# The input weight's square root moved from ScalarE to GpSimd as a power of one half, with the prelude and first block reordered

## The diff under test

The square root leaves ScalarE. VectorE now forms 0.25 - 0.25 a² with an extra pass, and GpSimd raises it to the power of one half in four pieces of 128x256, one for each pair and chunk, against a column of 0.5 read with a stride of zero. On TensorE the first projection goes ahead of the low-rank products and the third projection's second pair ahead of those of the last two weights. Which low-rank products ScalarE copies out of the accumulators changes (3, 2, 4, 5 in place of 3, 4, 5), and the copy of weight 2's high part goes behind the first block's squares and norms. VectorE interleaves scans and products by chunk, prepares whole weights after the second norm's statistics, and runs the chain of small operations for the state and its row in one go in the first block. The first tokens are loaded ahead of the vectors.

```diff
@@ -81,2 +81,3 @@
 NEARLY = 2
+COPIED = (3, 2, 4, 5)
 BY_POOL = (4, 5)
@@ -139,3 +140,3 @@
         LORA = sb("LORA", [P, 2, 2, D])
-        LO = [sb(f"LO{i}", [P, KC, D]) for i in range(3, NLIN)]
+        LO = {i: sb(f"LO{i}", [P, KC, D]) for i in COPIED}
         QI = [sb(f"QI{i}", [P, KC, D], I32) for i in range(NLIN)]
@@ -187,3 +188,3 @@
         ones = sb("ones", [P, 2 * LOW_ROW])
-        quarter = sb("quarter", [P, 1])
+        half = sb("half", [P, 1])
         identr = sb("identr", [P, P], F32R)
@@ -280,3 +281,3 @@
 
-            return (XB[:], flat3(T[:, 0]), flat3(T[:, 1]), flat3(B[0]), flat3(B[1]), XB[:])[i]
+            return (XB[:], flat3(T[:, 0]), flat3(T[:, 1]), flat3(B[0]), flat3(B[1]), flat3(T[:, 1]))[i]
 
@@ -314,4 +315,4 @@
 
-            sy.dma_start(vec[:], vec_d).then_inc(ld["vec"], 16)
             pair(0)
+            sy.dma_start(vec[:], vec_d).then_inc(ld["vec"], 16)
             sy.dma_start(WFOLD[:], wfold_d).then_inc(ld["fold"], 16)
@@ -376,3 +377,3 @@
                     elif i == NLIN - 1:
-                        pe.wait_ge(wf_done, 1)
+                        pe.wait_ge(lo_copied, COPIED.index(2) + 1)
                 for c in range(KC):
@@ -397,3 +398,3 @@
                     elif r == LN2:
-                        pe.wait_ge(lo_copied, 2)
+                        pe.wait_ge(lo_copied, COPIED.index(4) + 1)
                     elif r == LN3:
@@ -477,3 +478,3 @@
                 elif (use, b, j) == (0, 0, 1):
-                    pe.wait_ge((lru_done, lo_copied)[i], (1, 3)[i])
+                    pe.wait_ge((lru_done, wf_done)[i], 1)
                 elif b == 0:
@@ -542,3 +543,4 @@
                                 if use == 0:
-                                    pe.wait_ge(wf_done, 3)
+                                    pe.wait_ge(wf_done, 2)
+                                    pe.wait_ge(lo_copied, len(COPIED))
                                 else:
@@ -669,13 +671,12 @@
             gate_x(1)
-            lora(range(NLO))
             project1(0)
             project1(1)
-            lora((NLO,))
+            lora(range(NLO))
             fold_lru(0, 0)
             project3(0)
-            fold_lru(0, 1)
             project3(1)
-            fold_lru(1, 0)
+            lora(range(NLO, NLIN))
+            fold_lru(0, 1)
             turn_norm(LN2, 0)
-            lora((NLIN - 1,))
+            fold_lru(1, 0)
 
@@ -777,7 +778,2 @@
 
-            def input_weight(j):
-
-                act.wait_ge(aa_done, j + 1)
-                act.activation(GW[j][:], GW[j][:], ACT.Sqrt, scale=-0.25, bias=quarter[:]).then_inc(w_done, 1)
-
             def gelu_branch(j):
@@ -818,3 +814,3 @@
                 act.wait_ge(lora_mm, i + 1)
-                act.activation(LO[i - 3][:], lora_bank(i), ACT.Identity).then_inc(lo_copied, 1)
+                act.activation(LO[i][:], lora_bank(i), ACT.Identity).then_inc(lo_copied, 1)
 
@@ -846,4 +842,2 @@
             decay(1)
-            for j in range(NPAIR):
-                input_weight(j)
             act.wait_ge(gam_ready, 1)
@@ -851,6 +845,9 @@
                 gelu_branch(j)
-            lora_copy(3)
-            lora_copy(4)
+            for i in COPIED[:2]:
+                lora_copy(i)
+            for i in BY_POOL:
+                dequant(i)
             ln_squares(LN2, 0)
-            dequant(4)
+            for i in COPIED[2:]:
+                lora_copy(i)
             for c in range(KC):
@@ -858,5 +855,2 @@
             ln_squares(LN2, 1)
-            lora_copy(5)
-            dequant(5)
-            weight_high(2)
             act.wait_ge(bias_sum, 1)
@@ -868,5 +862,6 @@
                         if (use, b, j) == (0, 0, 0):
-                            for i in range(TPP):
-                                h_start_high(LN2, 1, i)
-                                ff_norms(use, b, j, (i,))
+                            ff_norms(use, b, j)
+                            weight_high(2)
+                            for c in range(KC):
+                                h_start_high(LN2, 1, c)
                         else:
@@ -912,2 +907,3 @@
             pool.memset(ones[:], 1.0)
+            pool.memset(half[:], 0.5)
             pool.memset(lrow[:].bitcast(F32), 0.0).then_inc(id_zero, 1)
@@ -988,2 +984,9 @@
 
+            def input_weight(j):
+
+                root = bass.AP(half, 0, [*half[:].ap[:1], [0, PT]])
+                pool.wait_ge(aa_done, j + 1)
+                for c in range(KC):
+                    pool.tensor_tensor(GW[j][:, c], GW[j][:, c], root, ALU.pow).then_inc(w_done, 1)
+
             for j in range(NPAIR):
@@ -991,6 +994,8 @@
             reduce_angles()
-            ln_rstds(LN2, 0)
+            for j in range(NPAIR):
+                input_weight(j)
             scale_weight(4)
-            ln_rstds(LN2, 1)
+            ln_rstds(LN2, 0)
             scale_weight(5)
+            ln_rstds(LN2, 1)
 
@@ -1207,7 +1212,7 @@
                 factor = 1.0 if i in BY_POOL else 1.0 / 7.5
-                if i < 3:
-                    dve.wait_ge(lora_mm, i + 1)
+                if i in COPIED:
+                    dve.wait_ge(lo_copied, COPIED.index(i) + 1)
                 else:
-                    dve.wait_ge(lo_copied, i - 2)
-                added = lora_bank(i) if i < 3 else LO[i - 3][:]
+                    dve.wait_ge(lora_mm, i + 1)
+                added = LO[i][:] if i in COPIED else lora_bank(i)
                 if i % 2:
@@ -1264,3 +1269,4 @@
                 dve.wait_ge(a_done, j + 1)
-                dve.tensor_tensor(GW[j][:], GA[j][:], GA[j][:], ALU.mult).then_inc(aa_done, 1)
+                link(dve.tensor_tensor(GW[j][:], GA[j][:], GA[j][:], ALU.mult))
+                dve.tensor_scalar(GW[j][:], GW[j][:], -0.25, 0.25, ALU.mult, ALU.add).then_inc(aa_done, 1)
 
@@ -1268,3 +1274,3 @@
 
-                dve.wait_ge(w_done, j + 1)
+                dve.wait_ge(w_done, KC * j + c + 1)
                 dve.wait_ge(u_done, j + 1)
@@ -1343,3 +1349,2 @@
             dve.memset(SQ[:, 0, 0:P], 0.0).then_inc(warm_set, 1)
-            dve.memset(quarter[:], 0.25)
             dve.memset(root_eps[:], math.sqrt(EPS))
@@ -1360,2 +1365,4 @@
             ln_norms(LN1, 1)
+            dve.wait_ge(bconv_mm, 1)
+            dve.tensor_tensor(bconv[:], B[1][:, 0:KC], vec[:, V_CONVB * KC:(V_CONVB + 1) * KC], ALU.add).then_inc(bconv_done, 1)
             for _ in range(NS):
@@ -1363,4 +1370,2 @@
                 beside(decay_chain, 1)
-            dve.wait_ge(bconv_mm, 1)
-            dve.tensor_tensor(bconv[:], B[1][:, 0:KC], vec[:, V_CONVB * KC:(V_CONVB + 1) * KC], ALU.add).then_inc(bconv_done, 1)
             dve.wait_ge(bconv_done, 1)
@@ -1369,4 +1374,5 @@
             scale_b(0)
-            gated(0)
             scale_b(1)
+            scale_weight(0)
+            gated(0)
             decay_squared(0)
@@ -1374,3 +1380,2 @@
             dve.tensor_copy(identr[:], ident[:])
-            scale_weight(0)
             chains(6)
@@ -1378,29 +1383,30 @@
             decay_squared(1)
-            whole_weight(0)
-            for c in range(KC):
-                gated_input(0, c)
-            for c in range(KC):
-                scan(0, c)
+            gated_input(0, 0)
+            scan(0, 0)
+            gated_input(0, 1)
+            scan(0, 1)
+            scale_weight(1)
             gated_input(1, 0)
-            for c in range(KC):
-                product(0, c)
+            product(0, 0)
             gated_input(1, 1)
+            product(0, 1)
             scan(1, 0)
-            add_to_x(a_tiles, (p3_mm, 0), 0, 0, (0,))
             scan(1, 1)
-            add_to_x(a_tiles, (p3_mm, 0), 0, 0, (1,))
-            ln_stats(LN2, 0)
+            add_to_x(a_tiles, (p3_mm, 0), 0, 0, (0,))
             for c in range(KC):
                 product(1, c)
-            scale_weight(1)
+            add_to_x(a_tiles, (p3_mm, 0), 0, 0, (1,))
+            ln_stats(LN2, 0)
+            scale_weight(2)
+            add_to_x(a_tiles, (p3_mm, 0), 0, 1, (0,))
             ln_norms(LN2, 0)
-            add_to_x(a_tiles, (p3_mm, 0), 0, 1)
+            add_to_x(a_tiles, (p3_mm, 0), 0, 1, (1,))
             ln_stats(LN2, 1)
-            whole_weight(1)
+            whole_weight(0)
             ln_norms(LN2, 1)
-            scale_weight(2)
+            whole_weight(1)
             whole_weight(2)
             scale_weight(3)
-            lru_weight()
             whole_weight(3)
+            lru_weight()
             dve.wait_ge(bias_sum, 1)
@@ -1412,3 +1418,2 @@
                     ln_stats(LN3, 0, (i,))
-                    beside(state_chain, 2 if i == 0 else NS)
 
@@ -1431,5 +1436,6 @@
                     whole_weight(4 + j)
-                beside(lru_chain, (0, 4, 8, 8, NS, 0)[2 * b + j])
-                if (b, j) == (2, 0):
-                    beside(state_chain, 2)
+                if (b, j) == (0, 0):
+                    beside(lru_chain, NS)
+                if (b, j) == (0, 1):
+                    beside(state_chain, NS)
 
```

(64 more changed lines are left out.)

## The program it belongs to

```python
def rglru(xc):                                   # in the first update
    r = sigmoid(xc @ Wa.T + ba)
    i = sigmoid(xc @ Wx.T + bx)
    a = exp(-8.0 * softplus(-Lam) * r)
    g = sqrt(1.0 - a * a) * (i * xc)             # the square root of this study
    h = a * h + g                                # scan over the 512 tokens
def attn_a(x):
    x1 = gelu(x @ Wp1.T + bp1)
    x2 = relu((x @ Wp2.T + bp2) @ conv_w.T + conv_b)
    return (x1 * rglru(x2)) @ Wp3.T + bp3
def ffn(x):                                      # three blocks of two layers
    h = x
    for blk in range(3):
        y = gelu(layernorm(qlora(h, 2 * blk)) * gamma + beta)
        h = qlora(y, 2 * blk + 1) + h
    return h                                     # qlora: (q / 7.5 - 1) * scale, plus la, lb, plus bias
x = x + attn_a(layernorm(x)); x = x + ffn(layernorm(x))
x = x + attn_b(layernorm(x)); x = x + ffn(layernorm(x))
```

## Baseline

| | |
|---|---|
| time, median of 3 runs | 121.58 us (121.07 to 123.13) |
| the profiled execution's own time | 121.51 us |
| its span, slowest core | 119.7 us (the cores: 116.5 to 119.7) |
| mean granted TensorE clock of that core | 0.957 of full speed |
| busy: PE / DVE / ACT / POOL | 107.5 / 82.4 / 67.8 / 42.3 us |
| share of the chain that ended last: PE / DVE / ACT / DMA / POOL | 65% / 11% / 6% / 6% / 5% |
| DMA moved | 8.68 MB, nearly all within the first 30 us |

### Its profile

How to read it: one execution, slowest core, us unless ns; L and a number is a source line. 1 busy time by engine, 2 the same in 40 slices (tenths; PEclk the granted TensorE clock), 3 DMA queues, 4 the chain that set the end, 5 groups by cost and what they waited for, 6 DMA issues and landing times.

```text
span 119.7 us, 1992 instructions; the slowest of 8 cores (116.5 to 119.7 us)
## 1 busy us (share of the span) xinstructions
PE 107.5 (90%) x642; PEld 91.9 (77%) x642; DVE 82.4 (69%) x296; ACT 67.8 (57%) x176; POOL 42.3 (35%) x88
## 2 busy tenths in 40 slices
PE   6938999998999999479999697899899999999990
PEld 6937988877768878268988586795777899999790
DVE  1966815099997848960848999983855878778361
ACT  4000413679593353685889596824349877878710
POOL 6432176000000917453475271901336134421400
PEclk9997559999999999967999999999999999999999
DMA  1799999997000000000000000000000000000112
GB/s 11 131 316 363 308 266 368 308 337 268 17 0 0 0 0 3 8 0 0 3 0 0 0 5 0 0 0 0 0 0 0 5 0 3 0 0 5 41 45 90
DMA packets 3998, 8.68 MB, mean 73 GB/s; under 512 B 586, under 2 KB 1108, under 8 KB 3732
## 3 DMA queue, kind: packets, MB, share of 16 engines
q1 hardware_dynamic: 3988, 8.56, 22.8%
HBM read 8.03 MB, written 0.52 MB: 71 GB/s over the span
## 4 chain that ended last, share of the span: by engine, by line
PE 65%; DVE 11%; ACT 6%; DMA 6%; POOL 5%; issue 3%; SPq 1%; POOLq 0%; DVEq 0%
DMA WFOLD<-w_fold 6%; PE XA L619 4%; PE A L351 4%; PE T L548 4%; PE A L363 4%; POOL rstd L940 3%; PE BB L573 3%; PE BB L561 3%; PE A L469 3%; PE T L351 3%; PE BB L351 3%; PE BB L577 2%; PE BB L634 2%; PE BB L415 2%; DVE small L1079 2%
## 5 line engine op out<-in xcount | busy, mean ns | idle before, releaser
L940 POOL TENSOR_TENSOR rstd<-ss,mhalf 128x1 f32<-128x1 f32 x24 | 14.6, 623 | 27.6 <-ACT SQ L807 27.5
L934 POOL TENSOR_TENSOR rstd<-ve,mhalf 128x1 f32<-128x1 f32 x16 | 9.3, 596 | 37.1 <-ACT NRM L734 31.3
L830 ACT ACTIVATE G<-T,vec,gam 128x256 f32<-128x256 f32 x24 | 12.2, 560 | 4.4 <-PE T L548 4.4
L548 PE MATMUL T<-ident,NRM 128*128 128x128 f32 x48 | 9.8, 302 | 2.0 <-ACT NRM L815 1.8
L548 PEld LDWEIGHTS T<-ident,NRM 128*128 128x128 f32 x48 | 5.1, 144 | 5.4 <-ACT NRM L815 4.9
L1056 DVE TENSOR_SCALAR NRM<-X,nmean,rstd 128x256 f32<-128x256 f32 x12 | 5.8, 490 | 4.5 <-POOL rstd L934 4.1
L734 ACT ACTIVATE NRM<-X,sbias 128x256 f32<-128x256 f32 x12 | 6.0, 506 | 4.2 <-DVE sbias L1038 4.2
L363 PE MATMUL A<-W,HH 128*128 128x256 f32 x40 | 7.1, 294 | 1.0 <-DVE HH L1331 1.0
L1025 DVE CAST GH<-G 128x256 fp32r<-128x256 f32 x20 | 5.7, 292 | 3.2 <-ACT G L830 3.0
L929 POOL TENSOR_TENSOR W<-WF,W 128x512 fp32r<-128x512 f32 x6 | 7.7, 1287 | 0.0
L1321 DVE SCALAR_TENSOR_TENSOR HL<-BB,vec,HH 128x256 fp32r<-128x256 f32 x8 | 3.9, 484 | 5.6 <-ACT HH L824 5.4
(11 more groups left out here) (263 smaller groups left out, 299.2 us busy)
## 6 DMA issues: line engine op xcount, KB each, us to landing
QI<-q SPq DMA_DIRECT2D x6, 256.0 KB, 14.8
WF<-scales SPq DMA_DIRECT2D x6, 256.0 KB, 14.9
BN<-lru_b SPq DMA_DIRECT2D x1, 1024.0 KB, 11.2
CT<-lru_c SPq DMA_DIRECT2D x1, 1024.0 KB, 13.6
X<-x SPq DMA_DIRECT2D x2, 256.0 KB, 6.8
WFOLD<-w_fold SPq DMA_DIRECT2D x1, 512.0 KB, 7.6
WGATE<-w_gates SPq DMA_DIRECT2D x1, 512.0 KB, 8.6
WP<-w_p SPq DMA_DIRECT2D x2, 256.0 KB, 8.6
```

The source lines that it names most:

```text
L548: ins = pe.transpose(T[:, c, (t % TPP) * P:(t % TPP + 1) * P], NRM[:, t, c * P:(c + 1) * P], ident[:])
L830: act.activation(G[j][:, c], T[:, c, 0:PT], ACT.Gelu, scale=gam[:, b, c:c + 1], bias=col(V_BET + b, c)).then_inc(g_done, 1)
L934: pool.tensor_tensor(rstd[:, t:t + 1], ve[:, t:t + 1], mhalf[:], ALU.pow).then_inc(ln_rstd, 1)
L940: pool.tensor_tensor(rstd[:, t:t + 1], ss[:, t:t + 1], mhalf[:], ALU.pow).then_inc(ff_rstd, 1)
```

## Forecast, written ahead of the run

It took TensorE's order of work to bound the kernel up to about 43 us, then a relay of small steps to the second feed-forward layer. 121.6 + 20 (later transpose) - 4 (chain) gave about 137 us, range 113 to 180.

## Timing with the edit

The edit cost 128.1% of the run time.

| | before | after |
|---|---|---|
| time, median | 121.45 us (4 runs) | 276.59 us (275.9 to 278.43, 4 runs) |
| ratio | | 2.281 (95% interval 2.268 to 2.295): slower |
| the profiled execution's own time, its span | 121.51, 119.7 us | 275.9, 273.9 us |
| mean granted TensorE clock of that core | 0.957 | 0.701 |
| busy: PE / DVE / ACT / POOL | 107.5 / 82.4 / 67.8 / 42.3 us | 106.4 / 84.3 / 65.4 / 205.8 us |

The median of before is over four runs; one of them, at 123.13 us, was a slow execution and is left out of the ratio.

What follows compares the result with a forecast made beforehand.

Steps and rivals of the forecast that it cites:

- That the power would make the kernel slower: Whole kernel: four GpSimd powers ahead of both halves' work outweigh the savings; slower by over 2% given chance 0.55.
- How long a power of 256 columns takes: On GpSimd, ahead of the gated inputs: 9 us each, between bounds of about 1 and 85 us; four make 36 us.
- The path from the powers to the first feed-forward transpose: Behind the powers: multiply, scan, product, projection, first layer, squares and norm take about 9 us.
- The start of the powers, and the sum: First half's decay squared by 26.2 us, powers from 27 to 63 us, transpose at about 71, 20 us later.
- 4 us back behind the transpose from the chain of small operations: VectorE's state chain, drawn forward: stretches of 1.1 and 1.3 us and smaller ones, about 4 us, could be hidden.
- A cheap power would bring 114 us: GpSimd rival: 1 to 2 us per 256 columns, hidden behind projections, kernel near 114 us; faster by over 2%, chance 0.38.

## Review

### Why the direction was right and the size wrong

**The main cause.** A GpSimd power costs 0.33 us for the instruction and 0.159 us for each column of 128 values. Four powers of 256 columns are 164.4 us in one unbroken run that both pairs' gated inputs wait for, and beside it no other engine has more than 9 us of work to do. With the square root back on ScalarE and everything else of the change kept the kernel took 117.45 us in place of 276.59; that swap alone is worth 159.1 us. With the power over a quarter of the columns it took 154.06 us, and with a product in the power's place 118.31 us. With the power put alone into the old kernel it took 278.66 us.

**That the power would make the kernel slower, by more than the table load and the order could give back.** The direction was right, and in part by luck. The forecast saw that no row had a power wider than one column and that all four stand in front of both pairs' gated inputs. But it gave "slower" a chance of 0.55 only, put the break-even near 5 us for a power, and its own estimate above that was a guess between bounds of 1 and 85 us.

**How long a power of 256 columns takes: the step that failed.** The forecast took 9 us, between 1 us (it streams like a product) and 85 us (each column pays the 0.33 us by which a one-column power exceeded a small addition). It measured 41.1 us, half of the upper bound and four and a half times the estimate. The power does not stream as a product does: 0.159 us a column against 0.74 us for all 256 columns of a product with the same operands. The 0.33 us were read as the price of a column. By the runs a one-column power divides the other way, 0.33 us for the instruction and 0.16 us for the column; even so, the upper bound was the better guide. The two bounds lie a factor of 85 apart, and the range of 113 to 180 us was far too narrow for them: by its own bounds it should have reached past 400 us. 4 x (41.1 - 9) = 128 us of the miss of 140 us are this term.

The Trainium skill, in the GPSIMD Engine Reference, § 3.1 "Elementwise — side-by-side cycle accounting", gives about 2.6 cycles for an element of a two-input tensor_tensor, and for the engine a clock of 1.2 GHz; 256 columns by that are an estimate of 0.55 us. The product agrees: it took 0.74 us for 256 columns, and in the same trace one of 512 columns took 1.27 us, 0.53 us more. By the same clock the power's measured 0.159 us are an estimate of some 190 cycles for a column, far outside that rule.

**The path from the powers to the first feed-forward transpose.** The forecast added up 9 us of multiply, scan, product, projection, layer, squares and norm. It took 205.4 - 186.8 = 18.6 us. The trace of before already showed most of it: from the last gated input's end at 35.2 us to that transpose at 51.2 us it was 16.0 us. Between the same two events it was 15.8 us in the kernel with the root back on ScalarE and 17.0 us in the changed one, where the last gated input itself took 1.48 us more. The sum of single durations left out both tiles of the second pair, the low-rank products and the folding of the state matrix between them on TensorE, and the handoffs. After the wait TensorE also ran its first projections at the lower clock: 0.50 from 186 to 190 us and 0.55 from 190 to 194, with 587 ns on average for a matmul that had taken 378 before. This term was short by 9.6 us.

**The start of the powers, and the sum.** The powers began at 22.4 us and not at 27, as the first decay was squared earlier in the new order. So the transpose stands at 22.4 + 164.4 + 18.6 = 205.4 us, against 51.2 before. The miss of 140 us is 128 us for the powers, 10 us for the path behind them and the 4 us that did not come back behind the transpose, less 4.6 us for the earlier start; the rest is rounding, of which 1 us is the forecast's own, as 27 + 36 + 9 is 72 and not 71.

**4 us back behind the transpose from the chain of small operations.** Wrong. From the transpose to the end it took 68.5 us before and after on the slowest cores. With the root on ScalarE it took 67.4 us on the three cores whose clock stayed up and 69.7 us on the slowest, so at most about 1 us came back. The chain left the later layers, but in one piece in the first block it stood before the parts that TensorE needed: a wait of 2.93 us, and on the slowest core a granted clock of 0.50 from 55 to 61 us after it.

**A cheap power would bring 114 us.** This too was put too low. With a product in its place the kernel took 118.31 us, 3.1 us better than before and no better than with the root on ScalarE (117.45 us). So removing the table load of 1.28 us brought nothing that can be measured in this order: on cores at full clock ScalarE finished the Gelu 0.6 us sooner, counted from the start of the first projection, but the first feed-forward transpose came 0.9 us later. Two of VectorE's scans in between took 2.44 us beside a product on GpSimd, in place of 1.38 us. What the whole change gains lies in the reordering, nearly all of it ahead of the first feed-forward layer: 4.0 us of the kernel's time, and at the transpose 4.3 us on the slowest cores and 3.4 us between the medians of all cores.

**What stays open.** Only the tensor-tensor form with positive values and exponents of one half and minus one half was seen. Whether another form of the power or other data would cost less was not tried. Which of the moves ahead of the first decay brings the reordering's gain was not separated either. Nor does any run say why some cores kept the full clock after the wait of 2.9 us and others did not.

### What to carry to other kernels

A cost that a trace shows for one column only bounds the cost for 256, and loosely. Where no row shows an operation at its width, let the cost of one column times the columns stand as the upper bound that it is, give the estimate a range as wide as its bounds, and measure the operation at its real width before building an order around it. For the work behind a moved event take the time that the trace already shows between the same two events, rather than a sum of single durations. And before removing a table load, look at what the next engine waits for last: here 1.28 us saved gave nothing measurable, and the engine that took the work over paid 164 us for 1.34 us.

### What the runs showed of the hardware that was not expected

- A GpSimd power of 128xN: 0.54 to 0.60 us for N = 1, 10.5 us for 64, 41.1 us for 256, that is 0.33 us and 0.159 us a column. The first power, with other engines busy for its first 9 us, took as long as the three behind it. ScalarE's square root took 1.34 us for 128x1024 in two instructions.
- VectorE can take much longer beside a product on GpSimd: two scans 2.44 us in place of 1.38, and a gated input 1.48 us in place of 0.42.
- The chain of waits can put part of one long run of an engine's instructions down to "issue": 32.4 us of the 164.4 stood under that name.
- A wait of 2.93 us on TensorE was followed by 6 us at a granted clock of 0.50 on the slowest core, in which eight matmuls took 3.6 us instead of 1.9. On the eight cores the wait was the same within 0.03 us, and the clock behind it was anywhere from 0.50 to 1.00.
